# Attention scores as products of 64 rows, two heads in the two halves of the array

**Profiler page.** The page is one execution under the profiler, slowest core; times in us unless marked ns, Lnnn a source line. Parts: engine busy times, 40 slices in busy tenths (PEclk is TensorE's granted clock), DMA queues, the critical chain, the costliest instruction groups (busy, mean ns, idle before and its releaser), DMA issues.

```text
span 2060.4 us, 33568 instructions
## 1 busy us (share of the span) xinstructions
PE 1999.9 (97%) x9808; PEld 1492.4 (72%) x9809; DVE 1267.3 (62%) x2849; ACT 1049.1 (51%) x3805; POOL 548.6 (27%) x680
## 2 busy tenths in 40 slices
PE   6999999999999999999999999999999999999993
PEld 4887888766668888766667888766667888866662
DVE  3677878643357878643356788753356878853345
ACT  3646676633236666733335776643235677643231
POOL 2653322430022322430022222430022232520023
PEclk8999999999999999999999999999999999999997
DMA  5323330231112330231121330221121231122123
GB/s 155 110 68 115 107 108 3 77 95 46 53 55 83 106 106 6 77 89 46 48 62 55 118 125 5 77 80 50 43 67 56 106 110 36 47 81 59 45 71 96
DMA packets 89772, 151.56 MB, mean 74 GB/s; under 512 B 13666, under 2 KB 64564, under 8 KB 89524
## 3 DMA queue, kind: packets, MB, share of 16 engines
q1 hardware_dynamic: 75012, 113.07, 17.2%
q0 software_dynamic: 14624, 36.79, 6.3%
HBM read 108.22 MB, written 41.59 MB: 73 GB/s over the span
## 4 chain that ended last, share of the span: by engine, by line
PE 88%; DVE 6%; ACT 2%; DMA 1%; issue 1%; POOL 1%; SPq 0%; DVEq 0%; POOLq 0%; ACTq 0%
PE ps L843 23%; PE ps L862 11%; PE ps L741 11%; PE ps L814 9%; PE ps L763 8%; PE ps L789 4%; PE ps L778 4%; PE ps L852 3%; PE ps L761 2%; PE ps L749 2%; PE ps L723 2%; ACT parena L1162 2%; PE ps L837 2%; PE ps L667 1%; PE ps L705 1%
## 5 line engine op out<-in xcount | busy, mean ns | idle before, releaser
L843 PE MATMUL ps<-arena,xeT 128*128 x1120 | 528.0, 594 | 0.0
L1162 ACT ACTIVATE parena<-ps,nmax 112x112 f32<-112x112 f32 x1024 | 345.3, 389 | 86.6 <-DVE nmax L1493 86.5
L843 PEld LDWEIGHTS ps<-arena,xeT 128*128 128x128 f32 x1120 | 202.8, 192 | 142.0 <-issue 134.8
L522 POOL DMA_INDIRECT y_in<-sorted_y,pos x150 | 143.3, 955 | 590.6 <-DMA sorted_y<-tarena 414.9
L543 POOL TENSOR_TENSOR qk<-qk,rope 128x448 f32<-128x448 f32 x128 | 146.7, 1146 | 540.9 <-DVE rope L1476 540.9
L1210 ACT ACTIVATE parena<-ps,er 128x512 f32<-128x512 f32 x140 | 96.2, 687 | 376.2 <-PE ps L843 372.7
L741 PE MATMUL ps<-xnT,wqk_s 128*128 128x224 f32 x1280 | 273.6, 357 | 0.0
L862 PE MATMUL ps<-arena,tarena 128*128 x1120 | 265.3, 380 | 1.9 <-issue 1.1
L1162 ACT ACTIVATION_READ_ACCUMULATOR parena<-ps,nmax 112x1 f32 x1024 | 248.3, 242 | 0.0
L763 PE MATMUL ps<-qk 128*112 128x224 f32 x1024 | 235.8, 352 | 0.0
L741 PEld LDWEIGHTS ps<-xnT,wqk_s 128*128 128x128 f32 x1280 | 233.8, 191 | 2.2
(11 more groups left out here) (184 smaller groups left out, 2739.3 us busy)
## 6 DMA issues: line engine op xcount, KB each, us to landing
xe<-sorted_x SPq DMA_DIRECT2D x140, 130.0 KB, 2.1
sorted_y<-tarena SPq DMA_DIRECT2D x140, 128.0 KB
arena<-in_L_ffn_wg_dram SPq DMA_DIRECT2D x32, 512.0 KB, 3.6
arena<-in_L_ffn_wu_dram SPq DMA_DIRECT2D x32, 512.0 KB, 4.5
arena<-in_L_ffn_wd_dram SPq DMA_DIRECT2D x32, 512.0 KB, 5.4
arena<-in_ctx_dram SPq DMA_DIRECT2D x16, 375.0 KB
sorted_x<-tarena POOLq DMA_DIRECT2D x8, 568.8 KB, 4.7
qk<-in_L_ffn_wq_dram SPq DMA_DIRECT2D x4, 1024.0 KB, 6.0
```

The lines of the kernel that those rows point to most:

```text
L522: pool.indirect_dma_start(out=y_in[:, b % 2, k, :], out_offset=None, in_=sorted_y[0:2, :] if l == 0 else sorted_y[0:FIRST * SLOT, :] if b ...
L843: last = pe.matmul(ps[:, bank, :], xeT[u][:, k, :], w[:, bass.ds(e * 1024 + k * 512, 512)], start=(k == 0), stop=(k == KD - 1))
L1162: last = act.activation(prob[:, n, :], ps[0:S, bank, h * S:h * S + S], ACT.Exp, bias=nmax[:, b % 2, n:n + 1], scale=SCALE, accum_out=rsum[ ...
```

**Old kernel.**

- time, median of 3 runs: 2060.32 us (2056.31 to 2063.21)
- profiled execution: its time, its span: 2062.22 us, 2060.4 us
- TensorE matmul, busy: 1999.9 us (97%)
- TensorE weight load, busy: 1492.4 us (72%)
- VectorE / ScalarE / GpSimd, busy: 1267.3 / 1049.1 / 548.6 us
- granted TensorE clock, mean: 0.989
- score products, busy (L763): 235.8 us, 1024 instructions
- causal mask products, busy (L761): 92.9 us, 256 instructions
- sine products (L1476): 198.8 us, 320 instructions

**Reference program.**

```python
L, H, NH, NKV, HD, FF, E, K = (4, 256, 16, 4, 64, 512, 8, 2)
# per layer, x is [16, 112, 256]:
h = _rms(x, ln1_w[l])
q, k, v = h @ wq, h @ wk, h @ wv            # 16 query heads, 4 key and value heads, 64 wide
q = q * cos + rot_half(q) * sin             # rot_half: (-second half, first half) of the 64
k = k * cos + rot_half(k) * sin
scores = einsum('bhqd,bhkd->bhqk', q, repeat(k, 4)) / sqrt(64) + causal_bias
attn = softmax(scores)
x = clip(x + (attn @ repeat(v, 4)) @ wo, -100, 100)
x = clip(x + moe(_rms(x, ln2_w[l])), -100, 100)   # 2 of 8 experts for each token
```

**Patch.** The 64 features of a head are put in another order over the partitions, so that the two partners of a rotation lie 16 lanes apart in one group of 32 partitions. `rotate` brings the partner over with a lane shuffle into `rope` and multiplies it there by the sine, over all 128 partitions at once. The rotated keys are written once, by VectorE itself; `spread_keys` and its semaphore go. `scores` takes products over 64 rows, one head each, alternately in partitions 0 to 63 and 64 to 127, and writes them to two banks. The mask is now brought in by four products over 64 rows, two of 448 and two of 192 columns. `arrange_weights` copies in pieces of half the size, twice as many. The order of heads in the probabilities follows.

```diff
-DVE_LEAD = 3
-DVE_LAYER = 215
+DVE_LEAD = 8
+DVE_LAYER = 255
...
-        QKW = 12 * TN
-        qk = sb("qk", [128, 2 * QKW])
+        QKW = KD * (NH + NKV) * HD
+        qk = sb("qk", [128, QKW + 10 * TN])
...
-        k_flat = [qk[:, c * QKW + 8 * TN:(c + 1) * QKW] for c in range(2)]
-        keys = [k.rearrange("p (j x t) -> p j x t", j=2, x=2) for k in k_flat]
+        k_flat = [qk[:, c * QKW + 8 * TN:c * QKW + 10 * TN] for c in range(2)]
+        keys = [k.rearrange("p (x t) -> p x t", x=2) for k in k_flat]
...
                 if p == 0:
-                    pe.wait_ge(a_key, l * NP + g + 1)
+                    pe.wait_ge(d_rope, l * 40 + g * LOADS + 1)
                 pe.wait_ge(g_rope, l * 32 + g * 4 + 2 * p + 2)
-                for n in range(2 * p, 2 * p + 2):
-                    bank = n + score_bank(b, p) - 2 * p
-                    pe.matmul(ps[0:S, bank, 0:4 * S], ident_b[:, :], bc(causal_b[:, :], 1, [S, 4, S]), start=True, stop=False)
-                    for i in range(2):
-                        last = pe.matmul(ps[0:S, bank, i * 2 * S:(i + 1) * 2 * S], qT[g % 2][:, 2 * n + i, u * S:u * S + S],
-                                         keys[g % 2][:, :, p, u * S:u * S + S], start=False, stop=(i == 1))
+
+                def out(j):
+                    return ps[0:S, score_bank(b, p) + j, 0:GN].rearrange("q (h k) -> q h k", h=4)
+
+                for part, k0 in ((0, 0), (1, 64)):
+                    for j in range(2):
+                        js = slice(64 * j, 64 * j + 64)
+                        pe.matmul(out(j)[:, :, k0:S], rows_b[js, part, :], bc(causal_b[js, part, k0:S], 1, [64, 4, S - k0]),
+                                  start=(part == 0), stop=False)
+                for i in range(4):
+                    for j in range(2):
+                        js = slice(64 * j, 64 * j + 64)
+                        last = pe.matmul(out(j)[:, i, :], qT[g % 2][js, 4 * p + i, u * S:u * S + S],
+                                         keys[g % 2][js, p, u * S:u * S + S], start=False, stop=(i == 3))
                 last.then_inc(p_sc, 1)
...
-                        last = pe.transpose(ps[0:S, 4 + j, i * S:i * S + S], prob[:, p * 8 + i * 2 + j, :], ident[0:S, 0:S])
+                        last = pe.transpose(ps[0:S, 4 + j, i * S:i * S + S], prob[:, p * 8 + j * 4 + i, :], ident[0:S, 0:S])
...
-            def spread_keys(l, g):
-
-                act.wait_ge(d_rope, l * 40 + g * LOADS + 1)
-                for j in range(2):
-                    last = act.activation(k_flat[g % 2][:, j * GN:j * GN + GN], rope[0][:, :], ACT.Copy,
-                                          scale=cst[:, C_J + j:C_J + j + 1])
-                last.then_inc(a_key, 1)
...
             def rotate(step, l, g, m, bank, between=None):
 
                 dve.wait_ge(p_qk, l * 40 + g * LOADS + m + 1)
-                out_c = k_flat[g % 2][:, 0:GN] if m == 0 else q_flat[g % 2][:, (m - 1) * GN:m * GN]
-                src = ps[:, bank, 0:GN].rearrange("p (b t) -> p b t", b=GB)
-                s = rope[m % 2][:, :].rearrange("p (b t) -> p b t", b=GB)
-                dve.tensor_tensor(out_c.rearrange("p (b t) -> p b t", b=GB), src,
-                                  bc(cst[:, C_COS:C_COS + S], 1, [128, GB, S]), ALU.mult)
+                out_c = k_flat[g % 2] if m == 0 else q_flat[g % 2][:, (m - 1) * GN:m * GN]
...
-                    dve.wait_ge(a_key, l * NP + g + 1)
+                    dve.wait_ge(d_rope, l * 40 + g * LOADS + 1)
...
-                for a, z in ((0, 64), (64, 0)):
-                    ins = dve.tensor_tensor(s[a:a + 64], src[z:z + 64],
-                                            bc(cst[a:a + 64, C_SIN:C_SIN + S], 1, [64, GB, S]), ALU.mult)
+                alone(dve)
+                dve.stream_shuffle(rope[m % 2][:, :], ps[:, bank, 0:GN], [(i + 16) % 32 for i in range(32)]).then_inc(step.sem, 1)
+                step.n += 1
+                dve.tensor_tensor(tokens(out_c), tokens(ps[:, bank, 0:GN]), bc(cst[:, C_COS:C_COS + S], 1, [128, GB, S]), ALU.mult)
+                dve.wait_ge(step.sem, step.base + step.n)
+                ins = dve.tensor_tensor(tokens(rope[m % 2][:, :]), tokens(rope[m % 2][:, :]),
+                                        bc(cst[:, C_SIN:C_SIN + S], 1, [128, GB, S]), ALU.mult)
...
-                    ins = dve.tensor_tensor(rope[0][:, :], out_c, rope[0][:, :], ALU.add)
+                    ins = dve.tensor_tensor(out_c, out_c, rope[0][:, :], ALU.add)
                 ins.then_inc(d_rope, 1)
```

More of the change, by code:

```diff
@@ L58 @@
 C_T = C_M + MA
-C_J = C_T + NK
-C_CAUSAL = C_J + 2
-C_G = C_CAUSAL + S
+C_ROWS = C_T + NK
+C_CAUSAL = C_ROWS + 2 * S
+C_G = C_CAUSAL + 2 * S
 C_TRI = C_G + E
 C_END = C_TRI + E * E
-DVE_LEAD = 3
-DVE_LAYER = 215
+DVE_LEAD = 8
+DVE_LAYER = 255
 def constants():
@@ L78, in constants @@
     cos, sin = np.cos(angle).astype(np.float32), np.sin(angle).astype(np.float32)
[L79 to L82, removed]
+    for q in range(8):
+        a = q // 2 % 2
+        c[16 * q:16 * q + 16, C_COS:C_COS + S] = cos[16 * a:16 * a + 16]
+        c[16 * q:16 * q + 16, C_SIN:C_SIN + S] = (sin if q % 2 else -sin)[16 * a:16 * a + 16]
     t = np.arange(S)
@@ L90, in constants @@
     c[:, C_TRI:C_END] = (np.arange(E)[None, :] <= np.arange(E)[:, None]).reshape(-1)
-    c[0:S, C_CAUSAL:C_CAUSAL + S] = np.where(t[None, :] > t[:, None], np.float32(NEG), np.float32(0))
+    for j in range(2):
+        for part, n in ((0, 64), (1, S - 64)):
+            row = 64 * part + np.arange(n)[:, None]
+            c[64 * j:64 * j + n, C_ROWS + part * S:C_ROWS + part * S + S] = t[None, :] == row
+            c[64 * j:64 * j + n, C_CAUSAL + part * S:C_CAUSAL + part * S + S] = np.where(t[None, :] > row, np.float32(NEG), np.float32(0))
     c[:, C_H:C_H + PN] = -0.5
@@ L191, in xattn_ffn @@
         ident = cst[:, C_ID:C_ID + 128]
-        ident_b = sb("ident_b", [S, S], BF16)
-        causal_b = sb("causal_b", [S, S], BF16)
+        rows_b = sb("rows_b", [128, 2, S], BF16)
+        causal_b = sb("causal_b", [128, 2, S], BF16)
         low_b = sb("low_b", [S, S], BF16)
@@ L268, in xattn_ffn @@
             "p_v", "p_qk", "p_sc", "p_pt", "p_ot", "p_wo", "p_t2", "p_lg", "p_t1", "p_rt"))
-        a_key, a_v, a_exp, a_pt, a_ot, a_sq1, a_xn1, a_t1, a_sq2, a_t2, a_rt = (sem(n) for n in (
-            "a_key", "a_v", "a_exp", "a_pt", "a_ot", "a_sq1", "a_xn1", "a_t1", "a_sq2", "a_t2", "a_rt"))
+        a_v, a_exp, a_pt, a_ot, a_sq1, a_xn1, a_t1, a_sq2, a_t2, a_rt = (sem(n) for n in (
+            "a_v", "a_exp", "a_pt", "a_ot", "a_sq1", "a_xn1", "a_t1", "a_sq2", "a_t2", "a_rt"))
         d_rope, d_max, d_norm, d_wo, d_lg, d_x, d_yr, d_oh, d_rt, d_pos, d_te, d_out, d_gate = (sem(n) for n in (
@@ L506, in arrange_weights @@
                     for h in range(2):
[L507 to L513, removed]
+                        for a in range(2):
+                            for p in range(2):
+                                src = raw[:, k, 0:NH * HD].rearrange("x (p j i h a d) -> x p h a i j d", p=2, j=2, i=4, h=2, a=2)[:, p, h, a]
+                                dst = wqk_s[:, k, 2 + 4 * p:6 + 4 * p, :].rearrange("x i (j a h d) -> x h a i j d", j=2, a=2, h=2)[:, h, a]
+                                pool.tensor_copy(dst, src)
+                            src = raw[:, k, NH * HD:(NH + NKV) * HD].rearrange("x (p j h a d) -> x h a p j d", p=2, j=2, h=2, a=2)[:, h, a]
+                            dst = wqk_s[:, k, 0:2, :].rearrange("x p (j a h d) -> x h a p j d", j=2, a=2, h=2)[:, h, a]
+                            last = pool.tensor_copy(dst, src)
                 last.then_inc(aw_ready, 1)
@@ L1072, in make_bf16 @@
                 act.wait_ge(ld_const2, 16)
-                act.activation(ident_b[:, :], cst[0:S, C_ID:C_ID + S], ACT.Copy).then_inc(c_bf, 1)
-                act.activation(causal_b[:, :], cst[0:S, C_CAUSAL:C_CAUSAL + S], ACT.Copy).then_inc(c_bf, 1)
+                act.activation(rows_b[:, :, :], cst[:, C_ROWS:C_CAUSAL].rearrange("p (a k) -> p a k", a=2), ACT.Copy).then_inc(c_bf, 1)
+                act.activation(causal_b[:, :, :], cst[:, C_CAUSAL:C_G].rearrange("p (a k) -> p a k", a=2), ACT.Copy).then_inc(c_bf, 1)
                 act.activation(low_b[:, :], cst[0:S, C_LOW:C_LOW + S], ACT.Copy).then_inc(c_bf, 1)
@@ L1248, in iteration @@
                         square_out(b - 1)
-                    if not odd and g + 1 < NP:
-                        spread_keys(l, g + 1)
                     if odd and g + 2 < NP:
@@ L1272, in early @@
                         if at == 4:
-                            spread_keys(n, 0)
                             square_in(n, 3)
@@ L1348, in _ @@
                 if i == HEAD_STEP + 1:
-                    spread_keys(0, 0)
                     square_in(0, 2, True)
@@ L1460, in rotate, with tokens @@
                 dve.wait_ge(p_qk, l * 40 + g * LOADS + m + 1)
-                out_c = k_flat[g % 2][:, 0:GN] if m == 0 else q_flat[g % 2][:, (m - 1) * GN:m * GN]
```

(7 more changed lines are left out.)

**Outcome.** The edit saved 1.4% of the run time.

With the change the kernel takes 2030.12 us (2028.81 to 2030.28) against 2059.53 us before, both measured on the same chip: a ratio of 0.9857 (95% interval 0.9844 to 0.9869), 29.4 us or 1.4% faster. The profiled execution after has a span of 2028.2 us.

What follows compares the result with a forecast made beforehand. The prediction took VectorE's loop to bound the attention stage, with TensorE's scores having slack. Minus 15 us for scores and plus 14 us for rotations were summed as about minus 3 us, giving 2056 us, range 2028 to 2084.

Steps and rivals of the forecast that it cites:

- Scores would halve, weight loads included: Attention scores: a call of two banks falls from 1.9 to about 1.1 us if halves of the contraction run abreast.
- Most of it would become TensorE's waiting: Attention stage: most time the scores give back turns into TensorE waiting for exponentials that VectorE's maxima release.
- The gain at the layers' ends: Last rows of a layer and two calls ending the experts, where VectorE waits for scores: about 4 us a layer, minus 15 us.
- The rotation would cost 0.1 us more, 14 us in all: VectorE's rotations, 35 a layer: three full-width operations replace the old three, 140 x 0.1 = plus 14 us.
- setting the shuffle's lanes: Rotation on VectorE: 0.1 us added for setting lanes, beside a shuffle taken as 0.63 us.
- The loops: Attention stage: two loops run almost in step; VectorE spends 15.9 us from one row's maxima to the next, rarely waiting.
- a microsecond of slack: Attention stage: TensorE looks full, but its scores are ready about a microsecond before VectorE comes to them.
- ScalarE is not the limit: ScalarE loses its key copies, but it isn't the limit; no time was counted for this.
- forecast of faster: Whole kernel: 2056 us predicted, about minus 3 us; chance of faster 0.41, within 0.3% 0.26.
- minus 15 and plus 14 us: Minus 15 us from shorter scores at layers' ends and after the experts; plus 14 us from 140 rotations.
- its slower case: Halves' weight loads don't overlap, scores stay as long, shuffle costs 0.25 us more: 35 us, 2093 us; slower 0.33.

**Why the prediction was right, and its sum was not.**

The main cause of the 29.4 us: in the middle of the attention stage VectorE's loop and TensorE's work both filled the period, and the change shortened both. Two iterations (two rows, five rotations) took 32.51 us before. With the rotation changed alone they took 32.31 us, without a gap on TensorE; with the scores changed alone 32.52 us, of which TensorE stood still for 2.3 us; with both 31.62 us. These periods repeat, within 0.04 us, in the middle of every layer. The kernel gained 4.3 us with the rotation alone (2054.88 us), 9.3 us with the scores alone (2049.85 us), and 29.4 us with both: 29.4 - 4.3 - 9.3 = 15.8 us appear only when both are there.

**Scores would halve, weight loads included: right.** A call of scores was put at 1.1 us in place of 1.9; it measures 1.12 to 1.16 us. Two passes in the two halves of the contraction run abreast, as two in the halves of the output did before: sixteen passes of 112 columns take 0.96 us, where four of 224 over 128 rows, half the columns, took 0.92. The Trainium skill says the same of the loads (TensorE: Matmul & The Clock Gate, Part 3): weight loads overlap running products when the row group differs. The trace agrees: the 0.96 us hold sixteen loads of 175 ns each.

**Most of it would become TensorE's waiting: right as long as the rotation stays.** With the scores changed alone the middle iterations kept their 16.62 and 15.90 us, and TensorE stood still in them. The gain at the layers' ends was put at 15 us; that run measured 9.3 us.

**The rotation would cost 0.1 us more, 14 us in all: the step that failed.** It costs 0.28 us less, 1.64 us from start to start in place of 1.92, and setting the shuffle's lanes, put at 0.1 us, shows as 0.01 to 0.02 us. The estimate added durations. But in these traces a VectorE operation can start 0.07 to 0.10 us before the end of the one ahead, and the old rotation had lost that three times: each of its two sine products, and the cosine product that follows, began in another half of the partitions than the operation ahead, in what it read or in what it wrote. The trace before showed it, though not in the rows put on record: the cosine product of 0.62 us was followed after 0.64 us, a full-width addition of 0.63 us after 0.56 us. The 64 rows are not the cause: with both sine products taken from partition 0 all three holds went (1.60 us a rotation, 2015.84 us). The crossing from one half to the other is not the whole of it: with the halves read and written in place nothing crosses, and only one of three holds went (1.82 us, 2044.53 us). In every form tried there is a hold of about 0.1 us where the first partition changes, and none where it doesn't; a crossing without such a change was not run. The Trainium skill has this rule (VectorE: DVE Perf Modes, Two Vector instructions with no wait between them): an instruction is held until all earlier ones have finished if an input starts in another group of 32 partitions than the last read of the same memory, or its output in another than the last write. Both runs agree with it, at about 0.1 us for each hold. The prediction did not apply it.

**The loops: half seen.** The prediction held that VectorE's loop sets the period and that the scores have about a microsecond of slack. That VectorE's loop set the period was right: the odd iterations, with three rotations, went from 16.61 to 15.79 us, about 3 x 0.28 us. But a microsecond of slack for the scores was not a microsecond for TensorE's work. With the rotation alone two iterations became only 0.20 us shorter: TensorE had no gap in a stretch of 48.7 us, and in the even iterations VectorE waited for it, 0.25 us for scores and 1.24 us for a projection. With the scores shorter too, two iterations lost another 0.69 us. That is what makes the shorter scores worth more beside the shorter rotation than by themselves; the prediction gave their time in the middle of a layer no worth.

**ScalarE is not the limit: right as far as seen.** With its key copies back and the rotation changed, it is TensorE that has no gap, and ScalarE is busy 11.4 of 16 us. A run that brings back only the key copies was not made, nor one with the finer weight copies alone.

So the forecast of faster came true with luck. Its terms, minus 15 and plus 14 us, make minus 1 and not the minus 3 it states; it gave faster 0.41 and slower 0.33, and the time of its slower case, 2093 us, lies outside its own range. The 2030 us fall 2 us inside the lower end of a range of 56 us, with two errors that point the same way: a cost in place of a saving for the rotation, and no worth for the time that TensorE got back in the middle of the layers.

**What to carry to other kernels.**

Where two engines fill the same period, try a saving on each of them together before judging either: 4.3 and 9.3 us alone were 29.4 us together. On VectorE count from start to start, not by durations, and look for operations that begin in another group of partitions than their neighbours; each such step cost about 0.1 us here. A product over 64 rows can share the array with another one: here the halves alternated, each with its own bank, and a call of scores fell from 1.9 to about 1.1 us. Both halves in one bank were not tried.

**What was not expected of the hardware.**

Overlap on VectorE: operations of 0.60 to 0.61 us follow each other every 0.53 us when they begin in the same partitions, on 128 or on 64 rows; 0.63 to 0.64 us when the first partition changes. A lane shuffle of 128 x 448 fp32 from PSUM takes 664 ns, and its lane mask 0.01 to 0.02 us. A product from and to SBUF took 1.24 us in place of 0.61 while GpSimd worked on SBUF tensors, once in each layer. In those cases GpSimd's addition overlapped it for 0.75 us; where the addition overlapped it for 0.2 us, the product took 0.68 to 0.71 us. No run shows that the overlap is the cause.
